# Partition-wide weight maxima by DRAM and a broadcast load, the first part in two sets over two z banks, and tokens laid six to a partition, in an audio tower on one core

### What does this kernel compute?

```python
z = segs @ W + b;  u = z * tanh(effective_scale[0])
u_norm = maximum(norm(u), 1e-15)
y = tanh(u_norm) * u / u_norm
h = where(norm(y) > 0.996, y / norm(y) * 0.996, y)      # 4 x 832 x 128
x = layernorm(h)
q, k, v = (ifft(fft(x) * w_j).real for w_j in filters)
h = h + softmax(q @ k.T / sqrt(128)) @ v                # per signal
x = layernorm(h)
probs = softmax(x @ W_router); top 2 of 8, renormalised -> combine
h = h + sum_e combine[:, e] * (relu(x @ W1[e] + b1[e]) @ W2[e] + b2[e])
```

### Which lines change?

Each maximum that crosses partitions is written to DRAM by SyncE's queue and loaded back with a partition stride of zero, so that every partition holds all 128 partial maxima; VectorE reduces them. The absolute values of the 16 weight blocks are summed per partition on ScalarE (`Abs` with an accumulator) in place of being reduced by a maximum on VectorE: four blocks ahead of the first `shift_scale`, twelve in the first eight attention steps. The first part works in two sets of two signals, z of signal 1 goes to PSUM banks 6 and 7 instead of 2 and 3, and the order on every engine follows; the ball's factor is computed as min(tanh(norm), 0.996) / norm. GpSimd rescales the last two signals' rows (`embed`) after the W1 subtractions. In the first six tiles of a signal, token p*6+i is on partition p of tile i, where it was token i*128+p; the loads of windows, the token numbers and the reads and stores at the end follow. The four loads of the last tile's windows become one.

The diff without its declarations and some context:

```diff
+        mx_dram = nc.dram_tensor("mx_dram", [P * 5], F32, kind="Internal").ap()
...
-        SETS = ((0, 1), (1, 2), (2, B))
+        SETS = ((0, 2), (2, B))
...
+        def z_bank(b):
+            return 6 if b == 1 else 2
...
                 eng.dma_start(yin[b].rearrange("p i k d -> p i (k d)")[:, t:t + 3, :],
-                              y[b, t * P:(t + 3) * P, :].rearrange("(i p) d -> p i d", p=P)).then_inc(yin_ready[i], 16)
+                              y[b, 0:N - LAST, :].rearrange("(p i) d -> p i d", i=T - 1)[:, t:t + 3, :])\
+                    .then_inc(yin_ready[i], 16)
             if not side:
...
                 eng.wait_ge(sum_ready, i + 1)
-                eng.dma_start(out[b, t * P:(t + 3) * P, :].rearrange("(i p) d -> p i d", p=P),
+                eng.dma_start(out[b, 0:N - LAST, :].rearrange("(p i) d -> p i d", i=T - 1)[:, t:t + 3, :],
                               h[:, b * T + t:b * T + t + 3, :]).then_inc(st_out, 16)
...
                              bass.AP(tensor=x.tensor, offset=b * L,
-                                     ap=[[STRIDE, P], [STRIDE * P, T - 1], [1, SEG]])).then_inc(ld_seg[b], 16)
+                                     ap=[[STRIDE * (T - 1), P], [STRIDE, T - 1], [1, SEG]])).then_inc(ld_seg[b], 16)
                 if b == 0:
                     sp.wait_ge(ones_seg, 1)
-                sp.dma_start(seg[0:LAST, b, T - 1, 0:SEG],
-                             bass.AP(tensor=x.tensor, offset=b * L + STRIDE * P * (T - 1),
-                                     ap=[[STRIDE, LAST], [1, SEG]])).then_inc(ld_seg[b], 16)
+                    sp.dma_start(seg[0:LAST, :, T - 1, 0:SEG],
+                                 bass.AP(tensor=x.tensor, offset=STRIDE * P * (T - 1),
+                                         ap=[[STRIDE, LAST], [L, B], [1, SEG]])).then_inc(ld_last, 16)
             for dst, src in ((wr_sb, wr), (wr0_sb, wr0), (b2_sb, b2)):
...
+            def spread_max(q, c):
+                n = c.stop - c.start
+                flat = mx_dram[P * c.start:P * c.stop]
+                sp.wait_ge(mx_ready, q + 1)
+                sp.dma_start(flat.rearrange("(p c) -> p c", c=n), mx_part[:, c]).then_inc(mx_out, 16)
+                sp.wait_ge(mx_out, 16 * (q + 1))
+                sp.dma_start(mx_b[:, 0:P * n], bass.AP(tensor=flat.tensor, offset=P * c.start, ap=[[0, P], [1, P * n]]))\
+                    .then_inc(mx_red, 16)
+            spread_max(0, slice(C_G, C_1))
             sp.wait_ge(pad_const, 1)
...
+            spread_max(1, slice(C_1, C_2 + 1))
             sp.wait_ge(w1_ready, E)
...
-            norm(0)
-            norm(1)
-            inverse(0)
-            pool.wait_ge(mx_ready, 1)
-            pool.partition_all_reduce(mx_all[:, C_G:C_1], mx_part[:, C_G:C_1], P,
-                                      bass.bass_isa.ReduceOp.max).then_inc(mx_red, 1)
-            norm(2)
-            inverse(1)
-            inverse(2)
-            for b in range(B):
+            for q in range(2):
+                norm(q)
+                inverse(q)
+            for b in range(2):
                 embed(b)
...
                 for b in range(B):
-                    pool.iota(rows[k][:, b * T:b * T + T, ROW - 1].bitcast(I32), pattern=[[2 * P, T]], base=2 * N * b + k,
-                              channel_multiplier=2)
+                    base = 2 * N * b + k
+                    number = rows[k][:, b * T:b * T + T, ROW - 1].bitcast(I32)
+                    pool.iota(number[:, 0:T - 1], pattern=[[2, T - 1]], base=base, channel_multiplier=2 * (T - 1))
+                    pool.iota(number[:, T - 1:T], pattern=[[0, 1]], base=base + 2 * (N - LAST), channel_multiplier=2)
...
                 pool.tensor_tensor(raw[k], raw[k], w10_sb[k], ALU.subtract).then_inc(w1_ready, 1)
+            for b in range(2, B):
+                embed(b)
             pool.drain()
...
                     .then_inc(rstd_ready, 1)
-                if t == W_MAX - 1:
-                    pool.wait_ge(mx_ready, 2)
-                    pool.partition_all_reduce(mx_all[:, C_1:], mx_part[:, C_1:], P,
-                                              bass.bass_isa.ReduceOp.max).then_inc(mx_red, 1)
                 for _ in range(3 if t < NT - 4 else 2):
...
                 nc.scalar.copy(h[:, b * T:b * T + T, :].rearrange("p t d -> p (t d)"),
-                               banks(2, NP)).then_inc(z_ready, 1)
+                               banks(z_bank(b), NP)).then_inc(z_ready, 1)
             def tanh_norm(q):
-                act.wait_ge(clamp_ready, q + 1)
-                nc.scalar.activation(tmp[:, 2, cols_of(q)], tmp[:, 4, cols_of(q)], ACT.Tanh)\
+                act.wait_ge(sq_ready, q + 1)
+                nc.scalar.activation(tmp[:, 2, cols_of(q)], tmp[:, 1, cols_of(q)], ACT.Tanh)\
                     .then_inc(tanh_ready, 1)
...
-                act.wait_ge(nmf_ready, min(b, 2) + 1)
+                act.wait_ge(nmf_ready, b // 2 + 1)
                 if b:
...
+            summed = []
+            def weight_sum(k):
+                if k < E:
+                    act.wait_ge(w1_ready, k + 1)
+                else:
+                    act.wait_ge(ld_w2, 16)
+                i = len(summed)
+                summed.append(k)
+                if i >= 3:
+                    act.wait_ge(w_sum, i - 2)
+                at = 4 * (i % 3)
+                nc.scalar.activation(yb[:, at:at + 4, :].rearrange("p r d -> p (r d)"), raw[k], ACT.Abs,
+                                     accum_out=mx_w[:, k:k + 1]).then_inc(w_sum, 1)
...
             z_copy(0)
+            z_copy(1)
             seg_copy(2)
-            z_copy(1)
             seg_copy(3)
...
             z_copy(3)
+            for k in range(E, E + 4):
+                weight_sum(k)
             shift_scale(0)
             x_high(0)
+            shift_scale(1)
             tanh_norm(1)
-            shift_scale(1)
-            tanh_norm(2)
             act.wait_ge(splits_ready, 1)
...
                                          scale=inv2[:, C_R:C_R + 1]).then_inc(e_ready, 1)
+                if t < E:
+                    weight_sum(t)
+                    if t < 4:
+                        weight_sum(E + 4 + t)
                 k = t - W_SPLIT0
...
                     dve.wait_ge(scale_ready, 1)
-                    own.tensor_tensor(th[:, 1:2], th[:, 0:1], th[:, 0:1], ALU.mult)
-                dve.drain()
-                own.tensor_scalar(tmp[:, 0, c], tmp[:, 0, c], th[:, 1:2], float(P), ALU.mult, ALU.mult)
+                    own.tensor_scalar(th[:, 1:2], th[:, 0:1], th[:, 0:1], float(P), ALU.mult, ALU.mult)
+                dve.drain()
+                own.tensor_scalar(tmp[:, 0, c], tmp[:, 0, c], th[:, 1:2], MIN_NORM * MIN_NORM, ALU.mult, ALU.max)
                 dve.drain().then_inc(sq_in, 1)
...
                 c = cols_of(q)
-                fb_, (t1, t2, t3, t4) = f[:, c], (tmp[:, k, c] for k in range(1, 5))
+                fb_, (t1, t2, t3) = f[:, c], (tmp[:, k, c] for k in range(1, 4))
                 dve.wait_ge(sq_ready, q + 1)
-                own.tensor_scalar(t4, t1, MIN_NORM, None, ALU.max)
-                dve.drain().then_inc(clamp_ready, 1)
-                own.reciprocal(t3, t4)
+                own.reciprocal(t3, t1)
                 dve.wait_ge(tanh_ready, q + 1)
                 dve.drain()
-                own.tensor_tensor(t2, t2, t3, ALU.mult)
-                dve.drain()
-                own.tensor_tensor(fb_, t1, t2, ALU.mult)
-                dve.drain()
-                own.tensor_scalar(fb_, fb_, MIN_NORM, None, ALU.max)
-                dve.drain()
-                own.reciprocal(fb_, fb_)
-                dve.drain()
-                own.tensor_scalar(fb_, fb_, MAX_NORM, 1.0, ALU.mult, ALU.min)
-                dve.drain()
-                own.scalar_tensor_tensor(fb_, fb_, th[:, 0:1], t2, ALU.mult, ALU.mult)
+                own.scalar_tensor_tensor(fb_, t2, MAX_NORM, t3, ALU.min, ALU.mult)
+                dve.drain()
+                own.tensor_scalar(fb_, fb_, th[:, 0:1], None, ALU.mult)
                 dve.drain()
...
+            def all_max(q, c):
+                n = c.stop - c.start
+                dve.wait_ge(mx_red, 16 * (q + 1))
+                own.reduce_max(mx_all[:, c], mx_b[:, 0:P * n].rearrange("p (q c) -> p c q", c=n), AX)
+                dve.drain()
...
-            def w_max(first, end):
-                for k in range(first, end):
-                    if k == 0:
-                        dve.wait_ge(ld_w2, 16)
-                    elif k >= E:
-                        dve.wait_ge(w1_ready, k - E + 1)
-                    k = (k + E) % NCH
-                    own.reduce_max(mx_w[:, k:k + 1], raw[k], AX, apply_absolute_value=True)
             stats(0)
+            stats(1)
             squares(0)
...
             own.tensor_copy(cv32[:], ps[:, 6, 2 * P:3 * P])
-            stats(1)
-            squares(1)
-            ball(0)
+            dve.wait_ge(ld_small, 3 * 16)
```

(51 more changed lines are left out.)

### What does the profiler show before the change?

One profiled execution on the slowest core, in us unless ns is written; L12 is line 12 of the kernel. 1 busy time (PEld: TensorE's weight loads), 2 busy tenths in 40 slices (PEclk: granted clock), 3 DMA queues, 4 the chain that ended last, 5 costly groups with the idle time before them and its releaser, 6 DMA issues.

```text
span 341.0 us, 8428 instructions
## 1 busy us (share of the span) xinstructions
PE 243.9 (72%) x2763; PEld 216.6 (64%) x2763; DVE 222.3 (65%) x842; ACT 165.3 (48%) x349; POOL 164.9 (48%) x205
## 2 busy tenths in 40 slices
PE   4963054869999759999998620049999999999300
PEld 3963042648888558777777510049999999999200
DVE  4358657568998279989999877115565565565146
ACT  3233025654566427787877520015666666666200
POOL 0111246791111018855776877604666666666500
PEclk9985556999999959999999955559999999999855
DMA  6970000000010001210111222313333333331199
GB/s 134 383 334 0 1 2 0 11 0 1 2 32 2 23 3 39 80 41 25 62 57 44 71 67 79 81 40 80 99 81 96 83 91 86 88 84 50 20 306 291
DMA packets 29154, 26.13 MB, mean 77 GB/s; under 512 B 7729, under 2 KB 26726, under 8 KB 28728
## 3 DMA queue, kind: packets, MB, share of 16 engines
q1 hardware_dynamic: 20896, 15.53, 15.6%
q0 software_dynamic: 3680, 6.88, 6.4%
q10 hardware_dynamic: 4536, 3.18, 3.1%
HBM read 14.57 MB, written 9.63 MB: 71 GB/s over the span
## 4 chain that ended last, share of the span: by engine, by line
PE 44%; DVE 17%; issue 15%; POOL 13%; DMA 5%; ACT 2%; DVEq 2%; POOLq 0%; SPq 0%; ACTq 0%
POOL xbuf L411 8%; PE ps L990 6%; PE ps L991 6%; PE ps L992 6%; PE ps L1143 5%; PE ps L1200 4%; PE ps L1198 4%; PE ps L1199 4%; DVE nmax L765 3%; PE ps L1097 2%; PE ps L1159 2%; DMA probT<-ybuf 2%; POOL rstd L418 2%; PE ps L1008 2%; DVE wall L906 1%
## 5 line engine op out<-in xcount | busy, mean ns | idle before, releaser
L433 POOL DMA_INDIRECT ybuf<-yb,xin x59 | 58.0, 983 | 42.8 <-issue 29.4
L957 DVE SCALAR_TENSOR_TENSOR xTl<-ps,xTh 128x512 f16<-128x512 f32 x59 | 40.8, 692 | 36.6 <-ACT xTh L568 36.5
L568 ACT ACTIVATE xTh<-ps 128x512 f16<-128x512 f32 x59 | 35.2, 597 | 46.6 <-PE ps L992 46.6
L1143 PE MATMUL ps<-v,probT 128*128 128x128 f32 x392 | 52.3, 286 | 4.0 <-DVE h L833 3.9
L1143 PEld LDWEIGHTS ps<-v,probT 128*128 128x128 f32 x392 | 47.3, 196 | 6.7 <-DVE h L833 4.8
L992 PE MATMUL ps<-xeT,wall 128*128 128x128 f16 x236 | 44.2, 224 | 0.0
L991 PE MATMUL ps<-xeT,wall 128*128 128x128 f16 x236 | 44.2, 224 | 0.0
L990 PE MATMUL ps<-xeT,wall 128*128 128x128 f16 x236 | 44.1, 224 | 0.0
L1198 PE MATMUL ps<-wall,xTh 128*128 x236 | 42.9, 220 | 0.0
L1199 PE MATMUL ps<-wall,xTl 128*128 x236 | 42.9, 220 | 0.0
L1200 PE MATMUL ps<-wall,xTh 128*128 x236 | 42.8, 220 | 0.0
(11 more groups left out here) (222 smaller groups left out, 655.1 us busy)
## 6 DMA issues: line engine op xcount, KB each, us to landing
wall<-in_w SPq DMA_DIRECT2D x2, 2048.0 KB, 9.9
xin<-xbuf SPq DMA_DIRECT2D x59, 65.0 KB
rowB<-in_w SPq DMA_DIRECT2D x1, 1792.0 KB, 16.0
ybuf<-yb,xin POOLq DMA_INDIRECT x59, 2.4
rowB<-rowA SPq DMA_DIRECT2D x4, 192.0 KB, 2.5
prob<-ybuf SPq DMA_DIRECT2D x2, 384.0 KB, 6.0
yTh<-ybuf SPq DMA_DIRECT2D x2, 384.0 KB, 7.9
probT<-ybuf ACTq DMA_DIRECT2D x2, 384.0 KB, 8.4
```

The costliest lines, as they stand in the source:

```text
L433: pool.indirect_dma_start(ybuf, bass.IndirectOffsetOnAxis(ap=xin[:, n % RING, ROW - 1:ROW].bitcast(I32), axis=0), yb[:, n % RING, :], None ...
L957: own.scalar_tensor_tensor(hul[:, n % HR, :], ps[:, n % 4, :], 0.0, huh[:, n % HR, :], ALU.max, ALU.subtract).then_inc(hul_ready, 1)
L1143: last = mm(ps[:, 6, 0:P], probT[:, u, i * P:(i + 1) * P], v32[:, b * T + i, :], start=(i == 0), stop=(i == T - 1))
```

### How long did it take before?

| | |
|---|---|
| time, median of three runs | 338.77 us |
| the profiled execution: time, span | 342.77 us, 341.0 us |
| TensorE's mean granted clock, share of full | 0.855 |
| busy: TensorE, VectorE, ScalarE, GpSimd | 243.9, 222.3, 165.3, 164.9 us |
| 33 to 55 us (late first part): TensorE busy, granted clock | 5.54 us, 0.58 |
| 109 to 127 us (attention, around the second all-reduce) | 11.97 us, 0.78 |
| 70 to 109 us (early attention): TensorE, VectorE, ScalarE busy | 37.20, 33.51, 22.08 us of 39 |
| a Relu of 128x512 on ScalarE (expert stage), mean of one | 597 ns |
| reading one accumulator on ScalarE | 0.19 us |
| 205 to 232 us (attention to experts): TensorE busy | 6.75 of 27 us |

### What did the forecast say?

Around both changed reductions the prediction took GpSimd as the bound, standing still while a maximum crosses partitions. Its sum was 338.8 - 14 - 9.5 + 2 - 1 = 316.3 us; it predicted 317 us, range 309 to 327.

### Faster or slower?

New time over old: 0.9597, so faster.

| | before | after |
|---|---|---|
| median of ten runs | 341.67 us | 327.57 us |
| lowest and highest | 338.39, 343.21 | 325.26, 329.93 |
| ratio, 95% interval | | 0.9597 [0.9547, 0.9648] |
| the profiled execution, its span | 342.77, 341.0 us | 328.07, 326.2 us |
| mean granted TensorE clock | 0.855 | 0.887 |

The change takes 14.1 us off. The kernel before had medians of 341.67, 339.32 and 341.15 us in the three comparisons of this study, so kernels are compared by their ratio to the runs of before made beside them; the ratios use the fast executions alone and can differ a little from the quotient of the medians.

A forecast was written before the change was run, and what follows sets the result against it.

The forecast's parts named there:

- the term for the first part: First part: without the all-reduce and with two sets, GpSimd's last power ends near 37 us, bringing scores forward about 14 us.
- The second all-reduce, 9.5 us: Attention, between two tiles' reciprocal roots (113.2 and 126.30 us): removing the all-reduce saves a stall of about 9.5 us.
- all of that should reach the end: Attention: the whole 9.5 us stall shortens the kernel, as GpSimd is the limit right behind it, through the dispatches.
- ScalarE's sums, charged 2 us: First eight attention tiles: summing twelve weight blocks on ScalarE adds 1.6 us a tile for four tiles, charged as 2 us.
- The end, 1 us: End of the kernel: longer runs in memory may save 1 us on reading results; the sixteen additions of 0.56 us stay.

### Why was the prediction right in direction and wrong in size?

**The main cause of the gain** is that GpSimd no longer stands still for 13 us at each of two all-reduces. With both put back into the otherwise changed kernel the time is 340.1 us, 1.0025 of before [0.998, 1.007], against 327.42 us for the changed kernel beside it. Nobody waits for the maximum over DRAM: its store is issued at 21.66 us and its load at 24.63, and VectorE comes to read the result at 32.81. What is left of it is VectorE's reduce, 0.68 us the first time and 0.41 the second.

The prediction gave 317 us, 21.8 us less than the 338.8 it started from, with 309 to 327 as its range. Measured were 327.57 us against 341.67: 14.1 us less, and a time just above the range.

**The step that failed is the term for the first part.** The prediction let the last of GpSimd's powers end near 37 us instead of 51.62, which "brings the scores forward by about 14 us". They came forward by 5.8 us (first row maximum at 65.64 instead of 71.43). Two halves of that step were wrong.

First, the last power ended at 41.03 us and not near 37. GpSimd was free, but the power's input comes from VectorE: the second set's norms lay ready at 33.54, and VectorE began that set's ball at 36.79, after the maxima, the scales and the splits, 3.3 us later. With one engine out of the way the next in the same chain sets the pace. This part is read from the trace; no run isolates it.

Second, and not in the sum at all, everything behind the last power was taken as being as long as before. It was 24.6 us in place of 19.8, because the change also lets GpSimd start the eight W1 subtractions (9.8 us) 18 us earlier, and there they meet VectorE's normalisation of signal 3: four operations of 128x128 from SBUF took 4.92 us and not 1.11, about one subtraction (1.2 us) each. TensorE stood for 4.0 us and came back at the lower clock level, 1.76 us for seven transposes instead of 0.99. With nothing changed but the order on GpSimd (subtractions after the rescaling of signals 2 and 3), the four operations took 1.11 us, the stretch 19.7 us, and the kernel 320.6 us, 0.9457 of before [0.9399, 0.9515] against 0.9597. The diff showed the order, and the trace of before had the warning: beside GpSimd's rescaling at 51.6 us, two VectorE operations on 14 columns took 1.64 and 1.57 us, where their like took 0.17 at 44.2 to 44.6 us.

```profile
51.58 3.33 POOL L345 TENSOR_TENSOR h<-h,f 128x896 f32<-128x896 f32 x2
```

```profile
51.65 1.64 DVE L681 TENSOR_TENSOR frs<-f,tmp 128x14 f32<-128x14 f32 x1 [1.52 <-POOL tmp L339]
53.38 1.57 DVE L683 SCALAR_TENSOR_TENSOR nmf<-zmv,frs 128x14 f32<-128x14 f32 x1
```

The Trainium skill states this rule (SBUF — State Buffer, "Who interferes with whom"): VectorE and GpSimd share one pair of SBUF ports as an exclusive lock, contended for by a VectorE operation that runs in a two-port mode, or that has two inputs in SBUF while GpSimd's instruction reads SBUF, and the engine that comes second waits for the whole instruction. The traces agree for GpSimd's wide elementwise instructions: beside them VectorE's operations with all data in SBUF stretch to the length of GpSimd's, while the subtraction of 128x896 with one input in PSUM keeps its 1.09 us. They differ for its powers: beside a power of 14 columns, from 38.45 to 41.03 us, the same four operations took 1.11 us at 39.47. There the measurement decides: a power of this size did not hold VectorE.

**The second all-reduce, 9.5 us: mechanism right, size off.** The distance of the reciprocal roots that GpSimd takes in attention steps 8 and 9 fell from 13.64 to 5.82 us, 7.8 us. The prediction took the 13.1 us from the end of one root to the start of the next and subtracted a plain step of 3.7 us, but at this step VectorE must still turn the maxima into scales, from 107.70 to 109.57 us. That "all of that should reach the end" was wrong too: 1.0 us was given back by step 15, and in the old kernel with only this part changed 2.4 us by the last dispatch (the first slots were ready while GpSimd still stood, and its dispatches now wait for them: read from the trace, not tested); that kernel took 335.57 us, 0.988 of before [0.9815, 0.9944].

**ScalarE's sums, charged 2 us, cost nothing that can be seen.** From the first row maximum to the root of step 8 both kernels take 41.23 us; VectorE's maxima went in the same steps, and no run has the one without the other. In these steps the sums of 0.62 us lie in gaps in which ScalarE waited for TensorE.

**The end, 1 us, brought nothing.** From the last return of rows to the end it is 20.7 us before and 20.9 after, and with the old placement of tokens in the changed kernel the time is the same within the intervals (325.62 us, 0.9619 [0.959, 0.9649]). In the changed kernel VectorE waits for the reads until 313.37 us, 8.0 us after the last return; its additions, which the prediction took as fixed, fill most of the rest, to 323.86.

**A term that the sum did not have:** from the last dispatch to the first return of expert rows it was 13.8 us before and 11.3 after. The landing of the last scatter (3.52 against 2.14 us) and an earlier rise of TensorE's clock in the first expert step lie in it (the granted clock was 0.72 over 229 to 234 us before, 1.00 over 215 to 219 us after). The other kernels took 11.4 to 13.4 us there; what decides it stays open.

**The reordered first part is not idle ballast.** With the all-reduces gone from the old kernel, and nothing else, the ratio is 0.981; the full change has 0.960. With the all-reduces in place the rest of the change brought nothing, but that is a gain and a loss: the last power ended 5.6 us earlier than in before (2.3 us of early start taken off), and the stretch behind it took 25.3 us against 19.8, with the same collision of 4.93 us in it. What the reordered part would bring beside the all-reduces without the collision is not measured.

### What carries over to other kernels?

When an operation that stops an engine is taken away, follow what that engine will do in the time it gets back, and look at what runs beside it: here a block of GpSimd work slid 18 us forward into VectorE's critical operations and cost a quarter of what was to be had (a ratio of 0.960 instead of 0.946), and a change of order gave it back. Two changes on one chain of waits need not add up (the round trips brought 1.9% in the old order and 3.7% in the new one); test them together and each alone. A chain that loses its slowest link is paced by the next one (here VectorE's queue ahead of the second ball), so bound the gain by that engine's rows rather than by the length of the stall.

### What did the runs show of the hardware?

An all-reduce over partitions is shown as 0.38 us of work, and takes 12.9 to 14.1 us of GpSimd's time with no other work in it: 5.6 to 6.0 us ahead of the row and 6.8 to 7.7 behind it. It does so on three columns and on two alike, and the second time as the first. For the first one the prediction had counted only the 7.5 us from the row on. The lists of instructions by line have more on this: a pair of MODIFY_POOL_CONFIG in GpSimd's queue where the standstill begins (26.8 us), and another right behind the all-reduce (32.9 us; the first two of its four are at 1.8 us). For the first all-reduce of before:

```profile
L353 POOLq MODIFY_POOL_CONFIG  x2: 10/10/10, 26.8 to 26.9; - x2
L334 POOLq MODIFY_POOL_CONFIG  x4: 11/50/83, 1.8 to 32.9; - x4
```

The second all-reduce has its pairs at 113.4 and 119.4 us, and the changed kernel only one pair, at 1.5 us. The Trainium skill (GPSIMD Engine Reference, "Terminology") names loadable kernel libraries of GpSimd that `ModifyPoolConfig` fetches by DMA at run time. The pairs agree with an exchange of such a library ahead of the all-reduce and back behind it. A transfer that would show it is not in the trace of the first one (no packet in any queue from 26 to 40 us), and one of 0.02 MB in an instruction queue, between 123 and 124 us, is all that the second standstill has of that kind; so what fills the standstill stays open, and it was not tested.

TensorE's clock in the first microseconds differs between the traces of like programs. The chains of waits of before and of the old kernel with both round trips, the same fourteen matmuls:

```profile
8.13 3.28 PE ps L1008 x14
```

```profile
8.01 1.75 PE ps L1020 x14
```

The second is at the upper level already, and in that execution the first part runs some microseconds early (its profiled execution was the fastest of its four, 330.48 us). That kernel's trace is therefore compared here from mark to mark, and not from the start, and so is the one of the changed kernel with both all-reduces back, with 1.79 us for the fourteen.
